# ScalarE copies of transposed keys and queries as four-byte words, and a new order of the work on all engines

## The chip, the cores and the metric

The kernel runs on the 8 cores of one Trainium2 chip. Cores 0 to 3 form one die, cores 4 to 7 the other. Each core computes its own rows; the cores exchange nothing. The metric is the device time of the slowest core in microseconds (us), as the median over runs. Engines are called by the profile's names: PE (TensorE; PEld is its weight load), DVE (VectorE), ACT (ScalarE), POOL (GpSimd), SP (the engine that issues most DMAs).

## The reference, cut to what matters

Input `x` is 2 x 1024 x 128. Two blocks follow each other.

```
# block 1: attention that keeps the 8 largest scores of each row
x = x + attn1(layernorm(x));   scores = q k^T / sqrt(128), causal
keep top_k(scores, 8), softmax over these, times v, times Wo, + bo
# block 2: works on layernorm(x) =: y
h = rms(y, n1_w)
q, k = rms over each head of 8 channels (16 heads);  v = heads(h wv)
attn = softmax(q k^T / sqrt(8), causal);  ao = (attn v) wo;  first 32 channels set to 0
y = y + ao;  xf = rms(y, n2_w)
gate: softmax over 4 experts, keep the top 2, normalise
moe = sum over experts (gelu, silu, four-layer and three-layer networks of width 256)
x = x + y + moe (first 32 channels of moe set to 0)
```

## The kernel before, in words

**Split.** Four cores share one sequence of 1024 tokens. Each core does the whole first attention (8 tiles of 128 queries), since the second needs all keys; of the second block it computes only its own 256 tokens: 32 of every 128.

**Stages.** For tile n of the first attention PE writes scores into PSUM (`scores`), DVE finds the 8 largest (`top`) and marks them (`choose`), ACT exponentiates (`exp`), DVE masks (`select`), PE transposes (`turn`), ACT copies (`takeT`), PE multiplies with the values (`av`), DVE divides and adds (`rden`, `x1`) and takes statistics (`stats`). Pairs of tiles form four groups g = 0 to 3 of the second block: `z`, `zc` (normalise), `zT`, `takez`, `kq` (keys and queries on PE), `takekq`, then `rms.5g` to `rms.5g+4` on DVE with `seed` on ACT between, `kn` (scale heads).

**Three bf16 parts.** Keys and queries are split into three bf16 parts that lie side by side in `pad`: `hi` (ACT) writes the high part, `r1` (DVE, L513) the rest, `mid` (ACT, L758) the middle part, `lo` (L518, L519) the low part; `moreh` (L525) and `more` (L891, L892) write further copies of the parts. PE transposes `pad` into PSUM as bf16 against the identity `identb`: `keyT` (8 matrices), `qT`, and `qT2` once each row's largest score is known. They are copied to SBUF by `takeK` (L530, 1024 elements of bf16 in each partition), `takeQ` (L544, 512) and `takeQ2` (L551, 256).

**Row maxima.** `m.0` to `m.21` are 22 units of score matmuls (L1223, mask L1225). `mr.0` to `mr.21` (L902) are their maximum reductions on DVE. `most` (POOL) writes the maxima into `pad` for `qT2`. `m` needs `takeQ` of its query group and `takeK` of its keys.

**Steps.** 30 steps follow: `s2` (PE, L1239, some with a mask L1244), `e2` (ACT, exponential, L780), `v2` (PE, L1254). After steps 3, 7, 21 and 29 DVE copies the sums (`sums`, L924) and PE turns them (`back`). `y.0`, `y.1` (L909, L914) are statistics of the core's own rows, for which all eight `x1` must have been collected by DMA. Then `aoT`, `proj`, `x2`, `xfT`, gate (`logits`, `win`, `weights`), expert layers (`hb` on PE, L1287; `act` on ACT), `down` (L1297) and `out` (L1055).

**Order.** `SCHEDULE` is a list of items, each a name and a number: every engine walks through it and executes its own items in that order, one instruction queue for each engine. `@b` gives the PSUM bank; a unit `m`, an `s2` and wide `scores` and `turn` take two neighbouring banks. The bank is free once the item that had it before in the list has been read: PE waits for this. `SIDE` names the engine of items that more than one engine could do (v DVE, a ACT, p POOL). `idle` items are matmuls on zeros: 30, 8, 5 and 5 of them, and the last two wait for `agg.0` and `agg.1`.

Of the kernel before, what the change touches and what calls it, by code (L numbers as in the profile page):

```python
# [165 lines left out]
idle.0@7 lower.0 root.0 ln.0 ln.1 agg.0 ln.2 ln.3 agg.1 xn.0 root.1 fold.0@2 idle.1@0 idle.2@1 idle.3@3 xn.1 xT.0@4 xn.2 takefold.0 fold.1@6 takeX.0  # L166
q.0@4 takefold.1 ln.4 ln.5 takeq.0 xn.3 xT.1@6 ln.6 ln.7 takeX.1 scores.0@2 agg.2 scores.1@0 root.2 top.0 q.1@1 choose.0 top.1 vo.0@3 takeq.1 choose.1
negm.0 negm.1 xn.4 scores.2@4 xn.5 takevo.0 xn.6 xT.2@5 exp.0 xn.7 top.2 exp.1 scores.3@3 takeX.2 select.0 negm.2 select.1 choose.2 turn.0@6 turn.1@0
bias.0 takeT.0 q.2@1 top.3 takeT.1 exp.2 choose.3 av.0@5 takeq.2 av.1@2 rden.0 negm.3 select.2 scores.4@6 rden.1 bias.1 x1.0 exp.3 x1.1 stats.0
scores.5@0 stats.1 top.4 pads.0 pads.1 select.3 scores.6@2 z.0 negm.4 choose.4 zroot.0 exp.4 top.5 values.0 turn.2@5 takeT.2 zc.0 turn.3@6 nqk.0  # L170
negm.5 takeT.3 choose.5 av.2@7 exp.5 scores.7@5 top.6 select.4 negm.6 select.5 av.3@0 choose.6 exp.6 vo.1@1 rden.2 rden.3 x1.2 x1.3 zT.0@7 top.7
takevo.1 turn.4@2 takez.0 turn.5@0 takeT.4 stats.2 negm.7 stats.3 pads.2 v.0@7 select.6 takeT.5 pads.3 kq.0@3 takeV.0 z.1 av.4@2 choose.7 zroot.1
takekq.0 exp.7 turn.6@3 zc.1 rden.4 rms.0 zT.1@1 av.5@0 takez.1 rms.1 x1.4 takeT.6 select.7 kq.1@2 seed.0 rden.5 stats.4 x1.5 turn.7@3 rms.2 takekq.1
stats.5 rms.3 z.2 rms.4 av.6@0 zroot.2 kn.0 takeT.7 rms.5 hi.0 zc.2 rms.6 av.7@7 r1.0 seed.1 rden.6 mid.0 rms.7 rms.8 moreh.0 rms.9 x1.6 kn.1 stats.6
zT.2@1 takez.2 rden.7 v.1@6 lo.0 takeV.1 kq.2@2 x1.7 hi.1 more.0 takekq.2 r1.1 keyT.0@3 moreh.1 mid.1 stats.7 keyT.1@2 rms.10 takeK.0 lo.1 v.2@1
rms.11 qT.0@4 z.3 takeV.2 more.1 zroot.3 seed.2 takeQ.0 qT.1@6 takeK.1 keyT.2@5 rms.12 kn.2 rms.13 keyT.3@3 rms.14 takeK.2 zc.3 m.0@0 takeQ.1 takeK.3
zT.3@4 mr.0 hi.2 m.1@5 takez.3 r1.2 m.2@0 moreh.2 mr.1 kq.3@7 mid.2 v.3@2 takekq.3 mr.2 lo.2 m.3@4 takeV.3 rms.15 most.0 m.4@6 more.2 most.1 rms.16
# [4 lines left out]
qT2.5@7 mr.15 v2.7 takeQ2.5 m.16@4 e2.8 heads.0 s2.8@6 mr.16 m.17@0 mr.17 s2.9@4 e2.9 m.18@6 sums.1 m.19@0 mr.18 most.7 qT2.6@2 m.20@3 takeQ2.6 mr.19
s2.10@5 e2.10 back.1@2 v2.8@7 mr.20 s2.11@0 e2.11 v2.9 v2.10 inverse.1 heads.1 s2.12@5 e2.12 s2.13@0 m.21@3 v2.11 mr.21 e2.13 s2.14@5 v2.12 e2.14
s2.15@0 e2.15 s2.16@2 s2.17@5 root.3 v2.13 e2.16 v2.14 v2.15 e2.17 s2.18@3 s2.19@1 v2.16@0 e2.18 aoT.0@6 qT2.7@5 e2.19 s2.20@3 takeQ2.7 v2.17 e2.20
v2.18 y.2 s2.21@1 takeA.0 s2.22@3 sums.2 e2.21 root.4 s2.23@5 v2.19 x2.0 e2.22 v2.20 proj.0@7 e2.23 s2.24@1 s2.25@3 x2.1 e2.24 v2.21 v2.22 v2.23 e2.25
s2.26@6 s2.27@1 x2.2 e2.26 v2.24 sums.3 v2.25 e2.27 s2.28@3 s2.29@5 e2.28 xfT.0@7 v2.26 v2.27 e2.29 v2.28 takeF.0 v2.29 act.0 back.2@2 hb.0@5 hb.1@3
inverse.2 back.3@6 heads.2 hb.2@1 inverse.3 gate.0@2 act.1 heads.3 hb.3@0 act.2 logits.0 logits.1 base.0 aoT.1@6 hb.4@2 logits.2 takeA.1 logits.3
act.3 hb.5@4 logits.4 act.4 silu.0 win.0 hb.6@5 win.1 act.5 proj.1@3 act.6 hb.7@2 win.2 x2.3 hb.8@4 win.3 act.7 x2.4 hb.9@0 silu.1 act.8 root.5
gtanh.0 hb.10@1 act.9 hb.11@7 x2.5 act.10 hb.12@3 weights.0 act.11 hb.13@5 glu.0 act.12 xfT.1@1 hb.14@6 glu.1 takeF.1 down.0@0 weights.1 act.13
weights.2 act.14 hb.15@1 weights.3 win.4 gate.1@2 weights.4 act.15 hb.16@4 logits.5 weights.5 down.1@6 logits.6 act.16 weights.6 weights.7 hb.17@7  # L190
logits.7 weights.8 hb.18@1 logits.8 hb.19@2 logits.9 out.0 gtanh.1 act.17 hb.20@5 win.5 act.18 win.6 act.19 down.2@3 win.7 weights.9 act.20 weights.10
hb.21@4 weights.11 silu.2 hb.22@7 act.21 out.1 down.3@0 act.22 win.8 out.2 hb.23@5 weights.12 silu.3 hb.24@6 out.3 act.23 weights.13 win.9 hb.25@1
weights.14 act.24 hb.26@0 weights.15 act.25 base.1 hb.27@5 weights.16 act.26 hb.28@3 weights.17 act.27 hb.29@7 glu.2 act.28 down.4@0 glu.3 act.29
# [1184 lines left out]
```

## Time and profile before

| | us |
|---|---|
| median of 3 runs | 102.62 |
| the runs | 102.49, 103.86, 102.62 |
| the profiled execution's own time | 102.22 |
| its span on the slowest core (core 7) | 100.4 |
| spans of the 8 cores | 100.0 to 100.4 |
| PE, DVE, ACT, POOL busy in the span | 93.8, 80.4, 68.2, 32.9 |

The span is the time from the first to the last instruction on the core; the execution's own time lies 1.8 us above it. Busy times are sums over records; those of PE contain the modelled end of each matmul, so PE near 100% may still have room. The granted TensorE clock is 1.000 on seven cores and 0.996 on core 6.

### The profile page before, as it was taken

The page shows a single profiled execution, that of the slowest core. Times are in us where ns is not written, and L with a number is a line of the kernel's source. Part 1 is how long each engine was busy: PE and PEld are TensorE (multiplying, and loading weights), DVE is VectorE, ACT ScalarE, POOL GpSimd, SP SyncE. Part 2 cuts the span into 40 slices and gives each one's busy share as a digit, 9 for nine tenths or more (in the row PEclk, how much of TensorE's full clock was granted, in tenths as well). Part 3 has the DMA queues.
Part 4 walks back from the last instruction along what each step waited for, and adds up shares of the span by engine and source line. Part 5 has one row for each costly group of instructions (what it writes and reads, how often), then busy time and mean ns, then how long its engine had stood idle before and what let it go on. Part 6 is the DMA issues. An engine that isn't in the chain of part 4 may idle for free.

```text
span 100.4 us, 3273 instructions; the slowest of 8 cores (100.0 to 100.4 us)
## 1 busy us (share of the span) xinstructions
PE 93.8 (93%) x1266; PEld 71.4 (71%) x1266; DVE 80.4 (80%) x256; ACT 68.2 (68%) x150; POOL 32.9 (33%) x98
## 2 busy tenths in 40 slices
...
DMA packets 2384, 4.19 MB, mean 42 GB/s; under 512 B 320, under 2 KB 1856, under 8 KB 2368
## 3 DMA queue, kind: packets, MB, share of 16 engines
...
HBM read 3.72 MB, written 0.13 MB: 38 GB/s over the span
## 4 chain that ended last, share of the span: by engine, by line
DVE 44%; PE 40%; issue 7%; DMA 4%; ACT 1%; DVEq 0%; SPq 0%
DVE mx L902 17%; PE ps L1287 9%; PE ps L1254 8%; PE ps L1239 5%; DVE repl L830 4%; DMA xs<-in_x 4%; PE ps L1223 4%; PE ps L1297 3%; DVE m L824 3%; DVE psel L838 3%; PE ps L1064 2%; DVE val L866 2%; PE ps L1154 2%; DVE st L853 2%; DVE xs L849 1%
## 5 line engine op out<-in xcount | busy, mean ns | idle before, releaser
L902 DVE TENSOR_REDUCE mx<-ps 128x1 f32<-128x768 f32 (+3 forms) x22 | 23.9, 1122 | 2.2 <-PE ps L1225 2.2
L780 ACT ACTIVATE pt<-ps 128x512 f32<-128x512 f32 (+3 forms) x30 | 19.3, 684 | 5.9 <-PE ps L1244 3.9
L1223 PE MATMUL ps<-kst,qst 64*64 64x512 bf16 (+1 forms) x96 | 13.5, 348 | 0.5 <-ACT kst L530 0.3
L1254 PE MATMUL ps<-pt,vg 128*32 128x128 f32 (+3 forms) x240 | 11.4, 301 | 0.0
L722 ACT ACTIVATE prob<-ps,negm 128x128 f32<-128x128 f32 (+7 forms) x8 | 5.8, 743 | 6.3 <-DVE repl L830 6.3
L1239 PEld LDWEIGHTS ps<-qst,kst 64*128 64x128 bf16 x240 | 5.4, 94 | 6.1 <-DVE mx L902 3.1
L1154 PE MATMUL ps<-xT,qT 128*128 128x512 f32 (+3 forms) x24 | 9.1, 502 | 0.3 <-ACT qT L709 0.2
L1169 PEld LDWEIGHTS ps<-vo,pselT 128*128 128x128 f32 x72 | 8.6, 191 | 1.0 <-issue 0.6
L1169 PE MATMUL ps<-vo,pselT 128*128 128x129 f32 x72 | 9.2, 277 | 0.0
L1239 PE MATMUL ps<-qst,kst 64*128 64x64 bf16 (+3 forms) x240 | 8.2, 196 | 0.8 <-DVE mx L902 0.8
L647 POOL CAST pad<-mx 128x8 bf16<-128x8 f32 x8 | 2.0, 251 | 20.1 <-DVE mx L902 20.1
L1225 PE MATMUL ps<-cst,identb 64*64 64x256 bf16 x64 | 8.5, 269 | 0.0
L530 ACT COPY kst<-ps 128x1024 bf16<-128x1024 bf16 x8 | 7.8, 1015 | 0.4 <-PE ps L1200 0.3
L1254 PEld LDWEIGHTS ps<-pt,vg 128*32 128x32 f32 x240 | 5.5, 109 | 2.4 <-issue 0.9
L803 ACT ACTIVATE hid<-ps 128x128 f32<-128x128 f32 x22 | 5.6, 277 | 2.0 <-PE ps L1287 1.7
L1223 PEld LDWEIGHTS ps<-kst,qst 64*64 64x64 bf16 x96 | 4.2, 105 | 3.2 <-ACT kst L530 0.7
L824 DVE MAX8 m<-ps 128x8 f32<-128x128 f32 (+7 forms) x8 | 6.1, 757 | 0.3 <-PE ps L1156 0.3
L1287 PE MATMUL ps<-xfT,w 128*128 128x128 f32 x36 | 6.0, 283 | 0.0
L830 DVE MATCH_REPLACE8 repl<-m,ps 128x128 f32<-128x128 f32 (+7 forms) x8 | 6.0, 748 | 0.0
L1116 PE MATMUL ps<-idle 128*128 128x128 bf16 x48 | 4.9, 287 | 1.0 <-DVE idle L808 1.0
L1154 PEld LDWEIGHTS ps<-xT,qT 128*128 128x128 f32 x24 | 3.9, 190 | 2.7 <-issue 2.3
L838 DVE SCALAR_TENSOR_TENSOR psel<-repl,prob 128x128 f32<-128x128 f32 (+7 forms) x8 | 5.8, 747 | 0.0
...
## 6 DMA issues: line engine op xcount, KB each, us to landing
...
```

Source lines behind the costliest of these rows:

```text
L780: nc.scalar.activation(pt[:, n % NPT, :, :, 0:wdt], two("s2", n, 2 * CH).rearrange("p (a n q) -> p a n q", a=2, n=4)[:, :, :, 0:wdt], ACT. ...
L824: v.max(m8[:, n, :], two("scores", n, P * (n + 1))).then_inc(topped, 1)
L830: v.match_replace(out=repl[:, n % 2, 0:wdt], in_to_replace=m8[:, n, :], in_values=two("scores", n, wdt), imm_value=MARK).then_inc(chosen, 1)
L838: v.scalar_tensor_tensor(out=psel[:, n % 2, 0:wdt], in0=repl[:, n % 2, 0:wdt], scalar=MARK, in1=prob[:, n % 2, 0:wdt], op0=ALU.is_equal, o ...
L902: v.tensor_reduce(mx[:, g, p:p + np_], two("m", n, np_ * keys).rearrange("p (n k) -> p n k", n=np_), AX_X, ALU.max, negate=True).then_inc( ...
L1154: last = mm(bank[:, 0:wdt], qT[:, n * P:(n + 1) * P], xT[:, k0:k0 + wdt], start=True, stop=not diag)
L1169: last = mm(bank_of(what, n)[:, 0:D + 1], pselT[:, n % 2, kb * P:(kb + 1) * P], vo[:, kb, :], start=(kb == 0), stop=(kb == n))
L1223: last = mm(both[rr, at:at + wdt], stack(g)[rr, p + i, :], kst[rr, p + i, k0:k0 + wdt], start=True, stop=not diag)
L1225: last = mm(both[rr, at + wdt - 2 * P:at + wdt], identb[rr, rr], mask_q[rr], start=False, stop=True)
L1239: last = mm(banks[:, a, i, 0:half], kst[rr, p, kb * P:(kb + 1) * P], ql, start=(i == 0), stop=not diag, skip_group_check=True)
L1254: last = mm(bank[32 * i:32 * i + 32, :, at:at + half], vg[:, kb, 4 * quad + i, :], pt[:, n % NPT, :, i, 0:half], start=first, stop=final)
L1287: last = mm(bank_of(what, n)[:, 0:P], wt, rr, start=(q == 0), stop=(q == nr - 1))
```

## The change

It has two parts.

1. **Copies as words.** The copies of transposed keys and queries read PSUM and write SBUF as f32 words, each two bf16 values: half as many elements. All of `takeQ` (4) and `takeQ2` (8) are now ACT's; before, DVE did the four `takeQ` and two of the `takeQ2`. The two `moreh` of ACT are copied as words too; those of DVE (groups 1 and 3) stay as they were. POOL builds the bf16 identity in `seedb`, and ACT copies it as words to `identb` after its table load; `scores` waits for that.
2. **Order.** `SCHEDULE` is another list: other positions on PE, DVE, ACT and POOL, and other banks. Matmuls and reductions are the same ones. The last five `idle` matmuls stand in the middle of the program, ahead of `zT.2`.

```diff
-        "takeQ": "vvvv",
-        "takeQ2": "aavaaaav",
+        "takeQ": "aaaa",
+        "takeQ2": "aaaaaaaa",
...
-m.9@5 more.3 s2.3@1 mr.8 keyT.6@0 e2.3 keyT.7@2 mr.9 takeK.6 qT.3@1 takeQ.3 takeK.7 s2.4@4 v2.2 most.5 v2.3 y.0 e2.4 m.10@0 sums.0 y.1 s2.5@6 mr.10
+s2.2@0 nqk.0 m.6@4 m.7@2 mid.1 s2.3@6 zroot.2 rms.8 rms.9 v2.0@1 takekq.2 v2.1 v2.2 v2.3 m.8@5 qT.3@4 r1.0 lo.0 more.0 rden.6 r1.1 rden.7 moreh.1
...
+        seedb = sb("seedb", [P, P], BF16)
...
-        def more_high(eng, copy, g):
+        def more_high(eng, copy, g, view):
             eng.wait_ge(hi_ready, g + 1)
             for s in (1, 2):
-                ins = copy(parts3(g, s), parts3(g, 0))
+                ins = copy(view(parts3(g, s)), view(parts3(g, 0)))
...
+        def words(ap):
+            return ap.bitcast(F32)
...
-            copy(kst[:, :, t * P:(t + 1) * P], bank_of("keyT", t).bitcast(BF16).rearrange("p (n k) -> p n k", n=PAIRS)).then_inc(side_signal("takeK", t), 1)
+            copy(words(kst[:, :, t * P:(t + 1) * P]), bank_of("keyT", t).rearrange("p (n k) -> p n k", n=PAIRS)).then_inc(side_signal("takeK", t), 1)
...
-            t4 = bank_of("qT", g).bitcast(BF16)[:, 0:PAIRS * SLOT].rearrange("p (n x) -> p n x", n=PAIRS)
-            copy(stack(g), t4).then_inc(side_signal("takeQ", g), 1)
+            t4 = bank_of("qT", g)[:, 0:PAIRS * SLOT // 2].rearrange("p (n x) -> p n x", n=PAIRS)
+            copy(words(stack(g)), t4).then_inc(side_signal("takeQ", g), 1)
...
+            act.wait_ge(const_ready, 2)
+            nc.scalar.copy(words(identb[:]), words(seedb[:])).then_inc(identb_ready, 1)
...
                     pe.wait_ge(const_ready, 3)
+                    pe.wait_ge(identb_ready, 1)
```

**Place 1: DVE, from the high parts of group 0 to those of group 1.** L513 (now L515) is `r1`, L518 and L519 (L520, L521) `lo.0`, L891 and L892 (L898, L899) `more`, L842 (L849) `rden`, L849 (L856) `x1`. Before:

```order
L513 TENSOR_TENSOR kq<-kq,pad 128x384
L842 RECIPROCAL rden<-ps 128x1
L874 TENSOR_TENSOR scr<-inv 128x48
L876 SCALAR_TENSOR_TENSOR scr<-scr,val 128x48
L878 SCALAR_TENSOR_TENSOR inv<-scr,inv 128x48
L849 SCALAR_TENSOR_TENSOR xs<-ps,rden,xq 128x128
L853 BN_STATS st<-xs 128x6
L842 RECIPROCAL rden<-ps 128x1
L518 TENSOR_TENSOR pad<-kq,pad 128x2x16x8
L519 TENSOR_TENSOR pad<-kq,pad 128x16x8
```

And now:

```order
L881 TENSOR_TENSOR scr<-inv 128x48
L883 SCALAR_TENSOR_TENSOR scr<-scr,val 128x48
L885 SCALAR_TENSOR_TENSOR inv<-scr,inv 128x48
L515 TENSOR_TENSOR kq<-kq,pad 128x384
L520 TENSOR_TENSOR pad<-kq,pad 128x2x16x8
L521 TENSOR_TENSOR pad<-kq,pad 128x16x8
L898 COPY pad<-pad 128x2x16x8
L899 COPY pad<-pad 128x16x8
```

Seven instructions stood between `r1.0` and `lo.0`; now none does, and `lo.0` needs ACT's `mid.0`, which needs `r1.0`.

**Place 2: DVE, among the reductions, from the two `moreh.3` copies (L525, L527) on.** Before:

```order
L525 COPY pad<-pad 128x3x16x8 x2
L891 COPY pad<-pad 128x2x16x8
L892 COPY pad<-pad 128x16x8
L902 TENSOR_REDUCE mx<-ps 128x1 x2
L544 COPY qst<-ps 128x8x64
L909 BN_STATS so<-xo 128x6 x2
L924 COPY avs<-ps 128x256
L914 BN_AGGR mo<-so 128x2 x2
L902 TENSOR_REDUCE mx<-ps 128x1 x4
```

And now:

```order
L527 COPY pad<-pad 128x3x16x8 x2
L909 TENSOR_REDUCE mx<-ps 128x1
L898 COPY pad<-pad 128x2x16x8
L899 COPY pad<-pad 128x16x8
L931 COPY avs<-ps 128x256
L909 TENSOR_REDUCE mx<-ps 128x1 x10
```

`sums.0` (L924, now L931) stood behind `mr.9`; now it stands ahead of `mr.7`. `takeQ.3` (L544) is gone, and `y.0`, `y.1` have moved behind `mr.19`.

**Place 3: PE, from `m.19` on.** Four L1223 (now L1231) with their mask (L1225, now L1233) are one unit `m`; L1071 with 64x64 is `qT2.6`, L1239 (L1247) an `s2`, four L1254 (L1262) a `v2`. Before:

```order
L1223 MATMUL ps<-kst,qst 64x512 x4
L1225 MATMUL ps<-cst,identb 64x256 x2
L1071 MATMUL ps<-identb,pad 64x64 x8
L1223 MATMUL ps<-kst,qst 64x512 x4
L1225 MATMUL ps<-cst,identb 64x256 x2
L1239 MATMUL ps<-qst,kst 128x128 x8
L1064 MATMUL ps<-ident,avs 128x128 x2
L1254 MATMUL ps<-pt,vg 32x256 x4
L1239 MATMUL ps<-qst,kst 128x128 x8
L1254 MATMUL ps<-pt,vg 32x256 x8
```

And now:

```order
L1231 MATMUL ps<-kst,qst 64x512 x4
L1233 MATMUL ps<-cst,identb 64x256 x2
L1247 MATMUL ps<-qst,kst 128x128 x8
L1262 MATMUL ps<-pt,vg 32x256 x4
L1247 MATMUL ps<-qst,kst 128x128 x8
L1262 MATMUL ps<-pt,vg 32x256 x4
L1231 MATMUL ps<-kst,qst 64x512 x4
L1233 MATMUL ps<-cst,identb 64x256 x2
L1071 MATMUL ps<-identb,pad 64x64 x8
```

`s2.10`, `v2.8`, `s2.11` and `v2.9` now stand between `m.19` and `m.20`; they came behind `m.20`. `m.21`, which stood behind `s2.13`, is now ahead of it.

## Rows read from the trace of the kernel before

**Rows 1.** The page: the span, and the chain that ended last by engine.

```profile
span 100.4 us, 3273 instructions; the slowest of 8 cores (100.0 to 100.4 us)
...
DVE 44%; PE 40%; issue 7%; DMA 4%; ACT 1%; DVEq 0%; SPq 0%
```

**Rows 2.** Busy time in stretches: PE, PEld, DVE, ACT, POOL, granted clock, DMA.

```profile
36.00:44.00 8.00, 6.95 (x106) 6.06 (x104) 7.68 (x28) 7.53 (x18) 4.95 (x9) 1.00 0.02 4
44.00:52.00 8.00, 7.36 (x126) 5.54 (x122) 7.76 (x15) 6.71 (x16) 2.64 (x10) 1.00 0.01 3
52.00:60.00 8.00, 7.61 (x148) 4.55 (x148) 7.25 (x16) 6.61 (x11) 3.41 (x8) 1.00 0.01 2
60.00:68.00 8.00, 7.83 (x136) 4.18 (x132) 7.80 (x14) 3.68 (x7) 0.45 (x2) 1.00 0.01 4
68.00:73.00 5.00, 4.87 (x76) 2.39 (x76) 4.97 (x9) 3.55 (x5) 0.45 (x2) 1.00 0.00 0
73.00:78.00 5.00, 5.00 (x131) 2.95 (x127) 1.37 (x3) 4.40 (x9) 1.34 (x4) 1.00 0.01 3
```

**Rows 3.** Timeline of DVE: start, duration, instruction, and idle time before it.

```profile
44.27 1.23 DVE L902 TENSOR_REDUCE mx<-ps 128x4 f32<-128x1024 f32 x1 [0.20 <-PE ps L1225]
...
52.77 1.23 DVE L902 TENSOR_REDUCE mx<-ps 128x2 f32<-128x1024 f32 x1 [0.43 <-PE ps L1225]
...
58.90 0.48 DVE L909 BATCH_NORM_STATS2 so<-xo 128x6 f32<-128x128 f32 x2
59.70 0.42 DVE L924 COPY avs<-ps 128x256 f32<-128x256 f32 x1 [0.32 <-PE ps L1254]
60.04 0.24 DVE L914 BATCH_NORM_AGGREGATE mo<-so 128x2 f32<-128x6 f32 x2
60.47 4.62 DVE L902 TENSOR_REDUCE mx<-ps 128x1 f32<-128x1024 f32 x4 [0.20 <-PE ps L1225]
...
69.22 3.49 DVE L902 TENSOR_REDUCE mx<-ps 128x1 f32<-128x1024 f32 x3
...
74.48 1.23 DVE L902 TENSOR_REDUCE mx<-ps 128x1 f32<-128x1024 f32 x1 [1.33 <-PE ps L1225]
```

**Rows 4.** Groups of DVE by shape: the copies that leave DVE.

```profile
L544 DVE COPY qst<-ps 128x512 bf16<-128x512 bf16 x4 | 1.7, 416 | 0.0
...
L551 DVE COPY qst<-ps 128x256 bf16<-128x256 bf16 x2 | 0.6, 286 | 2.7 <-PE ps L1071 2.7
```

**Rows 5.** Groups of ACT by shape: copies of bf16 and of f32.

```profile
L530 ACT COPY kst<-ps 128x1024 bf16<-128x1024 bf16 x8 | 7.8, 1015 | 0.4 <-PE ps L1200 0.3
...
L551 ACT COPY qst<-ps 128x256 bf16<-128x256 bf16 x6 | 2.2, 370 | 2.1 <-PE ps L1071 2.1
...
L525 ACT COPY pad<-pad 128x384 bf16<-128x384 bf16 x4 | 1.9, 517 | 0.0
...
L712 ACT COPY vo<-ps 128x512 f32<-128x512 f32 x2 | 1.2, 582 | 0.4 <-PE ps L1144 0.4
...
L703 ACT COPY xT<-ps 128x256 f32<-128x256 f32 x2 | 0.7, 372 | 1.5 <-PE ps L1064 1.5
```

**Rows 6.** Timeline of PE: `keyT.6` and `.7`, `v2.2` and `.3`, `m.10` and `s2.13`.

```profile
56.98 1.17 PE L1200 MATMUL ps<-identb,pad 128*128 128x128 bf16 x16
...
59.09 0.54 PE L1254 MATMUL ps<-pt,vg 128*32 128x128 f32 x16
59.70 0.62 PE L1223 MATMUL ps<-kst,qst 64*64 64x512 bf16 x4
...
73.39 0.33 PE L1239 MATMUL ps<-qst,kst 64*128 64x96 bf16 x8
```

**Rows 7.** Timeline of ACT: the exponential of step 3.

```profile
57.09 0.38 ACT L780 ACTIVATE pt<-ps 128x256 f32<-128x256 f32 x1 [0.76 <-PE ps L1244]
```

**Rows 8.** Timeline of PE at the start: `fold.0` on core 7, then on core 3.

```profile
4.15 0.74 PE L1128 MATMUL ps<-w 128*128 128x128 f32 x2
...
4.16 0.49 PE L1128 MATMUL ps<-w 128*128 128x128 f32 x2
```

More of the change, by code:

```diff
@@ L165 @@
 SCHEDULE = """
[L166 to L177, printed above, removed]
@@ L182 @@
[L182 to L193, printed above, removed]
@@ L194 @@
-out.4 down.5@5 down.6@4 out.5 down.7@0 out.6 out.7
+takefold.0 ln.0 ln.1 takeX.0 idle.0@3 agg.0 pads.0 pads.1 root.0 root.1 takeq.0 fold.0@2 idle.1@1 idle.2@4 xT.0@2 ln.2 ln.3 fold.1@3 values.0 pads.2
+q.0@2 agg.1 takefold.1 takeX.1 takeq.1 exp.0 xT.1@5 exp.1 xn.0 xn.1 xn.2 xn.3 scores.0@2 scores.1@6 root.2 q.1@1 takevo.0 vo.0@3 takeX.2 ln.4 ln.5
+ln.6 scores.2@0 ln.7 takeT.0 exp.2 agg.2 takeT.1 top.0 takeq.2 xT.2@4 negm.0 negm.1 negm.2 exp.3 choose.0 scores.3@2 exp.4 turn.0@7 turn.1@6 takeT.2
@@ new lines @@
+takeK.0 x1.6 x1.7 stats.6 stats.7 keyT.6@0 keyT.7@7 rms.10 m.9@2 more.1 takeQ.0 rms.11 qT2.2@1 qT2.3@4 m.10@6 s2.4@0 m.11@4 s2.5@2 z.3 rms.12 m.12@6
+rms.13 rms.14 s2.6@0 s2.7@2 seed.2 zc.2 zc.3 takeK.1 takeK.2 takeV.2 takeK.3 m.13@4 m.14@0 kn.1 mr.0 qT2.4@2 m.15@6 v2.4@2 v2.5 r1.2 m.16@3 takeQ.1
+mr.1 mr.2 qT2.5@1 v2.6 v2.7 rms.15 more.2 s2.8@5 rms.16 m.17@0 back.0@4 mr.3 s2.9@2 m.18@5 m.19@0 s2.10@2 v2.8@7 s2.11@5 hi.2 lo.1 v2.9 takez.3
+m.20@2 qT2.6@1 rms.17 rms.18 mid.2 rms.19 mr.4 mr.5 moreh.2 r1.3 moreh.3 s2.12@5 back.1@4 takekq.3 m.21@0 s2.13@2 s2.14@5 v2.10 v2.11 v2.12 takeV.3
@@ new lines @@
+seed.3 mr.6 more.3 takeQ2.0 takeQ2.1 s2.15@0 s2.16@5 sums.0 s2.17@3 takeK.4 takeK.5 v2.13 e2.0 takeQ.2 v2.14 v2.15 mr.7 mr.8 mr.9 mr.10 mr.11 mr.12
+mr.13 mr.14 mr.15 mr.16 sums.1 mr.17 inverse.0 heads.0 mr.18 mr.19 hi.3 e2.1 e2.2 s2.18@5 s2.19@1 mid.3 e2.3 takeQ.3 y.0 y.1 zroot.3 mr.20 mr.21
+inverse.1 heads.1 takeK.6 takeK.7 v2.16@0 v2.17 qT2.7@7 y.2 takeQ2.2 takeQ2.3 e2.4 e2.5 e2.6 e2.7 aoT.0@3 takeQ2.4 takeQ2.5 s2.20@4 s2.21@6 s2.22@1
+sums.2 e2.8 e2.9 e2.10 e2.11 v2.18 v2.19 v2.20 takeQ2.6 s2.23@5 e2.12 e2.13 e2.14 proj.0@7 x2.0 x2.1 x2.2 base.0 e2.15 e2.16 e2.17 e2.18 s2.24@1
@@ new lines @@
+s2.25@3 sums.3 v2.21 e2.19 v2.22 v2.23 logits.0 logits.1 logits.2 s2.26@5 s2.27@1 takeQ2.7 v2.24 v2.25 takeA.0 e2.20 e2.21 e2.22 e2.23 e2.24
+inverse.2 logits.3 logits.4 s2.28@3 inverse.3 xfT.0@7 s2.29@5 v2.26 v2.27 v2.28 v2.29 e2.25 e2.26 e2.27 gate.0@7 e2.28 heads.2 heads.3 weights.0
+win.0 back.2@5 hb.0@1 hb.1@4 back.3@0 win.1 win.2 hb.2@6 hb.3@7 hb.4@3 aoT.1@1 e2.29 weights.1 hb.5@0 hb.6@2 proj.1@1 takeF.0 hb.7@6 hb.8@5 act.0
+act.1 act.2 gtanh.0 hb.9@7 hb.10@3 hb.11@6 silu.0 silu.1 act.3 kn.2 hb.12@4 x2.3 hb.13@1 hb.14@5 takeA.1 act.4 act.5 act.6 act.7 down.0@3 act.8
```

29 lines of the change are left out of this document (20 added, 9 removed).

## The prediction

> **What bounds the kernel now.** I read the chain that ended last first: DVE holds 44% of it and PE 40%, ACT 1% [rows 1]. Then busy time by stretches, to see where each of the two rules [rows 2]. Up to 73 us DVE is never free for long: 7.68 of 8, 7.76, 7.25, 7.80 of 8 and 4.97 of 5. From 73 us on it drops to 1.37 of 5 while PE reads 5.00 of 5. So the program has two legs. In the first DVE must get through the row maxima; in the second PE must get through steps, experts and output. The legs join at `s2.13`, which PE starts at 73.39 [rows 6]; from there to the end of the span are 27.0 us [rows 1].
>
> The second thing to see in rows 2 is how little PE is idle in the first leg: 8.00 - 6.95, and so on, gives 1.05 + 0.64 + 0.39 + 0.17 + 0.13 = 2.38 us between 36 and 73 us. PE has work that it would do anyway. If DVE gets faster, PE can give back these 2.4 us and what is hidden in the modelled ends of its matmuls, no more. ACT is full only between 36 and 44 us (7.53 of 8) and has 4.3 us free between 60 and 68.
>
> Where DVE waits at all among the reductions, PE is late: 0.20 before the first, 0.43, then 0.32 before `sums.0` and 0.20 before the tenth [rows 3]. The last reduction waits 1.33, but nothing behind it was late.
>
> **Copies as words.** Six copies leave DVE: four of 416 ns and two of 286 [rows 4]. Four reductions in a row take 4.62 where one alone takes 1.23 [rows 3], so neighbours overlap by 0.07 to 0.1 us, and I count 0.35 and 0.22 for a copy. Before the last reductions stand five of them: 4 x 0.35 + 0.22 = 1.6 us off the DVE leg. The sixth (`takeQ2.7`) stands in the second leg, where DVE waits, and is worth nothing.
>
> ACT pays by element: 370 ns for 256 of bf16 and 372 for 256 of f32, 582 for 512, 1015 for 1024 [rows 5]. So a `takeK` of 512 words costs 0.58, not 1.02, and eight of them give 3.5 us back; `takeQ` of 256 words costs 0.37, four make 1.5; `takeQ2` of 128 words costs 0.37 - 128 x (0.582 - 0.372)/256 = 0.27, eight make 2.1 where six made 2.2; four `moreh` instructions of 192 words instead of 384 [rows 5] cost about 0.35 instead of 0.52, 0.7 less. ACT ends with 3.5 + 2.2 + 0.7 - 1.5 - 2.1 = 2.8 us less, most of it from 36 to 60 us. ACT is on 1% of the chain, so this pays only by making keys available earlier. The copy of the identity is one of 64 words between the table load and the first copy out of PSUM, where ACT waits for PE's `fold.0` at 4.15 and later [rows 8]; it is covered by that wait, and would cost its 0.2 us if the load were late.
>
> Against this stands a rule of the Trainium skill (ScalarE: Activation LUTs, Rules for kernel authors): simple elementwise work belongs on VectorE, which is up to about three times faster per element in bf16. By that rule `takeQ` would be worth 3 x 0.416 = 1.25 us on ACT, an estimate, and four would take back all that ACT gains. The rows go against it for PSUM sources: 416 ns on DVE for 512 of bf16 against 372 on ACT for the same bytes as words.
>
> **Order, up to the first reduction (44.27).** I carried DVE's items through the new list with the durations of the rows. The two copies `takeQ.0` and `.1` are gone: -0.7. The 0.20 wait goes, as `m.0` is ready earlier through the cheaper `takeK`: -0.2. Seven instructions that stood between `r1.0` and `lo.0` now stand elsewhere (place 1), so `lo.0` waits for `mid.0`, an ACT copy of 384 elements, some 0.5 [rows 5] and a handover: +0.6. The rest is some 0.2 of small waits. Sum: -0.5, bounds -1.1 (no new wait) and +0.3 (the copy `moreh.0` also in ACT's way, 2 x 0.35, and nothing else gained). The `idle` matmuls ahead of `zT.2` are five; PE does them while `zc.2` is made on POOL, so I cost them at nothing; uncovered they would be 0.3.
>
> **From the first reduction to the tenth (44.27 to 60.47).** Off: `takeQ.2`, `takeQ2.2`, `takeQ.3`, 0.35 + 0.22 + 0.35 = 0.9. Off here but back later: `y.0` and `y.1`, 0.48 + 0.24 [rows 3], less overlap, 0.65. Off: waits 0.43 + 0.32 + 0.20 = 0.95. New: `sums.0` stands ahead of `mr.7` (place 2) and needs `v2.3`, which needs `e2.3`, which stands behind `mid.3` on ACT. From the end of `mid.3`: 0.38 for the exponential [rows 7], then PE's `v2.2` and `v2.3`, 0.54 [rows 6]; DVE has one pair of short copies meanwhile. That wait I put at 0.9. Then `m.9` comes behind `keyT.6` and `.7` (1.17 [rows 6]), so the ninth reduction waits some 0.4. Sum: -0.9 - 0.65 - 0.95 + 1.3 = -1.2. With the -0.5 the tenth reduction starts at 60.47 - 1.7 = 58.8.
>
> **From there to `s2.13` (73.39).** On DVE: the three last reductions of rows 3 end at 69.22 + 3.49 = 72.7, of which `mr.20` is the last, so 12.2 after the tenth's start; plus the 0.65 of `y`, 12.9: 58.8 + 12.9 = 71.7. On PE: `m.10` starts at 59.70 and `s2.13` at 73.39, 13.7 [rows 6]. The same stretch now also holds `s2.4` (0.4, it was ahead of `m.10`) and `m.21` (0.6), but not `v2.10` (0.5), and can lose the 0.3 of idle time of rows 2: 13.9. `m.10` starts about 0.5 before its reduction, at 58.3: 72.2. So PE, not DVE, now sets `s2.13`, at 72.0 to 72.2: a gain of 1.3. That `s2.10`, `v2.8`, `s2.11`, `v2.9` are done earlier (place 3) fills PE but adds nothing to the sum; it lets ACT begin the second leg with one exponential fewer to do, for which I take 0.1.
>
> **The second leg (from `s2.13`).** The same matmuls remain, with `v2.10` in the place of `m.21`, and PE is full in it [rows 2]. The new positions of `gate.0`, `down` and `out` can only cost; `takeQ2.7` puts 0.27 on ACT. I take 0, bounds -0.3 and +0.6.
>
> **Sum.** -1.4 us. Against the profiled execution's 102.22 that is 100.8; that execution lies 0.4 below the median of 102.62, so as a median 101.2. Each part at its bounds gives -3.0 to +0.4.
>
> **Rivals.**
>
> 1. *PE gives back all its idle time.* The waits at `lo.0` and `sums.0` don't come, as ACT is less loaded, and PE runs through: -2.4 [rows 2], 100.2 as a median. For: the waits are sums of handovers in my walk, each with an error of 0.1 or so. Against: place 1 leaves nothing to cover ACT's copy. 22%.
> 2. *The gain is eaten before the join.* DVE gains 1.6, but PE at 13.9 us for the stretch from `m.10` on also meets ACT's exponentials in the order in which the banks come free, and the new waits cost another 1 us: 102.4. For: PE reads 98% busy from 60 to 68 us. 15%.
> 3. *The clock.* The last five `idle` matmuls stood ahead of `xT.0`; now PE has nothing there for about 0.5 us. The same two matmuls of `fold.0` took 0.74 on core 7 and 0.49 on core 3 [rows 8], so on core 7 the array still ran at the lower of its two levels (1.2, not 2.4 GHz) at 4 us. If it stays through the first scores, to about 12 us, PE's 6 us of work there take half as long again, +3.0, and 101.2 + 3.0 = 104.2, slower than before; it decides from the point where the level rises later than about 9 us, since half of this price eats the gain. Against: the forty-three other idle matmuls still run, and the stretch of 0.5 us is short. 5%. A rule of the Trainium skill stands behind it (TensorE: Matmul & The Clock Gate, Part 1): the engine's default state is the throttled one and sustained activity releases it. No run here shows yet which cores keep the low level for how long.
> 4. *Words are no cheaper.* If ACT paid by bytes, `takeK` would stay at 1.02 and the `takeQ` cost 0.58 each, 4 x 0.58 = 2.3 us more on ACT where it is at 7.53 of 8: DVE's 1.6 would be lost waiting for keys, about 103.1. Against: 370 and 372 ns for 256 elements of either type. 3%.
>
> My own forecast has the remaining 55%, from 100.6 to 101.9.
>
> **The numbers.** Predicted 101.2. The range of eight in ten runs from 99.9, 0.3 beyond rival 1, to 102.7, 0.3 beyond rival 2. The line of 2% (about what a measurement of this kernel tells from no change) lies at 100.57 and 104.67. Below it lies most of rival 1 and a little of my own: 0.23. Above lies rival 3 when the clock rises still later, and the tail of rival 4: 0.04. The rest, 0.73, is within 2%.
>
> **What would show it.** Right: no L551 or L544 rows on DVE; `takeK` at 0.58; the first reduction at 43.7 or 43.8; a DVE wait of 0.5 or more ahead of `sums.0`; the tenth reduction near 58.8; `s2.13` near 72.0; the stretch from there to the end as long as before. Wrong: reductions of DVE waiting for PE's masks (L1233) again and again, which means that PE ran out earlier than I think; PE idle in the expert layers; or first scores later than before, which would be the clock or the identity.

## The result, and the profile after

The changed kernel takes 99.77 us in the median (99.62 to 100.76, 4 runs) against 102.62 for the kernel before; the ratio is 0.974, with a 95% interval of 0.970 to 0.979. It is faster by 2.85 us, twice the forecast of 1.4. The median lies 0.13 us below the lower end of the range; taken by the ratio (102.62 x 0.974) it is 99.96, at that end. Its profiled execution took 99.84 us. In three of the experiments below one run of 113 to 114 us had a die at a lower granted clock, and their medians leave it out.

The span on the slowest core, and the chain by engine, against [rows 1]:

```profile
span 98.0 us, 3267 instructions; the slowest of 8 cores (96.9 to 98.0 us)
...
PE 43%; DVE 33%; POOL 7%; issue 5%; ACT 4%; DMA 4%; DVEq 1%; POOLq 0%
```

The same stretches as in [rows 2] (busy time of PE, PEld, DVE, ACT, POOL):

```profile
36.00:44.00 8.00, 7.39 (x113) 6.74 (x113) 6.67 (x27) 7.09 (x20) 5.11 (x9) 1.00 0.02 4
44.00:52.00 8.00, 7.92 (x138) 5.97 (x132) 7.93 (x15) 6.49 (x19) 3.82 (x11) 1.00 0.01 3
52.00:60.00 8.00, 7.88 (x168) 5.23 (x162) 7.90 (x13) 5.54 (x13) 2.59 (x15) 1.00 0.01 4
60.00:68.00 8.00, 7.91 (x146) 4.46 (x145) 7.97 (x12) 4.08 (x7) 0.90 (x4) 1.00 0.01 2
68.00:73.00 5.00, 5.00 (x94) 2.73 (x96) 4.65 (x9) 4.14 (x6) 0.00 (x0) 1.00 0.01 3
```

From 44 to 68 us PE and DVE are now both full. PE's idle time from 36 to 73 us fell from 2.38 to 0.90 us.

The timeline of DVE on core 6, against [rows 3] (reductions are L909, `sums` L931, `more` L898 and L899; this core's inputs came late, and it runs 0.6 us behind the median core from its first maximum search on). Reductions are counted as the items are, as in the prediction: the ninth is `mr.9`, the tenth `mr.10`:

```profile
37.66 0.42 DVE L520 TENSOR_TENSOR pad<-kq,pad 128x256 bf16<-128x256 f32 x1 [0.58 <-ACT pad L765]
...
42.41 0.21 DVE L881 TENSOR_TENSOR scr<-inv 128x48 f32<-128x48 f32 x1 [0.50 <-ACT inv L758]
...
44.09 1.21 DVE L909 TENSOR_REDUCE mx<-ps 128x4 f32<-128x1024 f32 x1
...
54.46 0.58 DVE L898 COPY pad<-pad 128x256 bf16<-128x256 bf16 x1
54.97 0.43 DVE L899 COPY pad<-pad 128x128 bf16<-128x128 bf16 x1
55.32 0.41 DVE L931 COPY avs<-ps 128x256 f32<-128x256 f32 x1
55.65 10.01 DVE L909 TENSOR_REDUCE mx<-ps 128x1 f32<-128x768 f32 x10
...
71.73 1.22 DVE L909 TENSOR_REDUCE mx<-ps 128x1 f32<-128x1024 f32 x1 [0.32 <-PE ps L1233]
```

The wait at `lo.0` is there (0.58). The one that I forecast at `sums.0` is not: its row has no bracket, and neither has the row of the ten reductions behind it.

ACT's copies by group (instructions, busy time and mean ns), against [rows 5]:

```profile
L535 ACT COPY kst<-ps 128x512 f32<-128x512 f32 x8 | 4.4, 589 | 0.5 <-PE ps L1208 0.4
L556 ACT COPY qst<-ps 128x128 f32<-128x128 f32 x8 | 1.9, 266 | 2.8 <-PE ps L1078 2.7
L549 ACT COPY qst<-ps 128x256 f32<-128x256 f32 x4 | 1.5, 379 | 1.6 <-PE ps L1078 1.5
L527 ACT COPY pad<-pad 128x192 f32<-128x192 f32 x4 | 1.2, 348 | 0.0
```

**The ruler for all that follows.** Inputs reach the cores at different times, up to 1 us apart in one execution, but from the first maximum search (`top.0`) on all cores keep the same distances. So the table gives the time between starts, median over the cores, from each kernel's profiled execution. `out.7` is the last output operation of DVE. What happens ahead of `top.0` is not in the table.

| kernel | `top.0` to `top.4` | to `mr.0` | to `mr.9` | to `mr.10` | to `e2.13` | to `out.7` | whole |
|---|---|---|---|---|---|---|---|
| before | 7.39 | 27.54 | 13.34 | 2.86 | 14.05 | 23.61 | 88.78 |
| changed | 7.82 | 26.40 | 13.46 | 0.89 | 13.61 | 23.61 | 85.79 |
| words_old_order | 7.39 | 27.54 | 13.34 | 2.72 | 14.04 | 23.61 | 88.64 |
| all_scalar_old_order | 7.39 | 27.54 | 13.49 | 2.72 | 14.05 | 23.61 | 88.78 |
| bf16_new_order | 7.81 | 27.41 | 15.55 | 1.75 | 13.67 | 23.71 | 89.90 |
| queries_on_vector_new_order | 7.80 | 27.16 | 13.64 | 2.24 | 13.62 | 23.60 | 88.07 |
| new_until_reduction_ten_then_old | 7.82 | 26.40 | 13.46 | 2.05 | 14.24 | 23.61 | 87.57 |
| old_until_reduction_ten_then_new | 7.38 | 27.55 | 13.49 | 2.73 | 13.62 | 23.61 | 88.37 |
| old_until_first_reduction_then_new | 7.37 | 27.56 | 13.57 | 0.89 | 13.62 | 23.61 | 86.61 |
| last_reduction_after_s213 | 7.81 | 26.40 | 13.46 | 0.89 | 13.47 | 24.55 | 86.60 |
| row_statistics_back | 7.82 | 26.40 | 13.46 | 1.55 | 13.58 | 23.60 | 86.42 |
| values_later | 9.16 | 26.40 | 13.46 | 0.89 | 13.62 | 23.60 | 87.14 |
| work_into_lo_wait | 7.82 | 26.52 | 13.46 | 0.89 | 13.62 | 23.61 | 85.91 |
| values_in_gap | 7.84 | 27.02 | 13.46 | 0.89 | 13.62 | 23.60 | 86.43 |

### The profile page after: what moved, and what is told of

Its sections match the earlier page's. It is cut to its first block, busy times and chain, and to the rows that moved or that the text cites. A ratio compares the mean times of both kernels' runs of the same rounds, so it can differ in the third digit from the quotient of the medians.

```text
span 98.0 us, 3267 instructions; the slowest of 8 cores (96.9 to 98.0 us)
## 1 busy us (share of the span) xinstructions
PE 92.4 (94%) x1266; PEld 71.7 (73%) x1266; DVE 79.2 (81%) x250; ACT 65.1 (66%) x157; POOL 32.1 (33%) x98
## 4 chain that ended last, share of the span: by engine, by line
PE 43%; DVE 33%; POOL 7%; issue 5%; ACT 4%; DMA 4%; DVEq 1%; POOLq 0%
PE ps L1295 9%; PE ps L1262 8%; DVE mx L909 7%; PE ps L1231 6%; PE ps L1247 5%; DVE m L831 5%; DVE repl L837 5%; DVE psel L845 5%; DMA xs<-in_x 4%; PE ps L1305 4%; PE ps L1071 2%; PE ps L1208 2%; PE ps L1233 2%; DVE tmp L496 2%; DVE tmp L490 2%
## 5 line engine op out<-in xcount | busy, mean ns | idle before, releaser
L909 DVE TENSOR_REDUCE mx<-ps 128x1 f32<-128x768 f32 (+3 forms) x22 | 23.7, 1116 | 0.4 <-PE ps L1233 0.3
L1231 PE MATMUL ps<-kst,qst 64*64 64x512 bf16 (+1 forms) x96 | 13.5, 349 | 0.0
L1262 PE MATMUL ps<-pt,vg 128*32 128x128 f32 (+3 forms) x240 | 10.3, 299 | 0.0
L1247 PEld LDWEIGHTS ps<-qst,kst 64*128 64x128 bf16 x240 | 5.4, 94 | 4.6 <-issue 1.4
L1247 PE MATMUL ps<-qst,kst 64*128 64x64 bf16 (+3 forms) x240 | 8.4, 196 | 0.2
L1233 PE MATMUL ps<-cst,identb 64*64 64x256 bf16 x64 | 8.4, 269 | 0.0
L1262 PEld LDWEIGHTS ps<-pt,vg 128*32 128x32 f32 x240 | 5.9, 109 | 1.9 <-ACT qst L556 0.2
L1231 PEld LDWEIGHTS ps<-kst,qst 64*64 64x64 bf16 x96 | 4.2, 105 | 3.1 <-issue 0.5
L736 ACT COPY pselT<-ps 128x128 f32<-128x128 f32 (+7 forms) x8 | 5.0, 641 | 1.9 <-PE ps L1170 1.8
L644 POOL TENSOR_SCALAR negm<-m 128x1 f32<-128x1 f32 x8 | 2.8, 352 | 9.0 <-DVE m L831 8.7
```

Of the source, the lines that this page charges most:

```text
L909: v.tensor_reduce(mx[:, g, p:p + np_], two("m", n, np_ * keys).rearrange("p (n k) -> p n k", n=np_), AX_X, ALU.max, negate=True).then_inc( ...
L1231: last = mm(both[rr, at:at + wdt], stack(g)[rr, p + i, :], kst[rr, p + i, k0:k0 + wdt], start=True, stop=not diag)
L1233: last = mm(both[rr, at + wdt - 2 * P:at + wdt], identb[rr, rr], mask_q[rr], start=False, stop=True)
L1247: last = mm(banks[:, a, i, 0:half], kst[rr, p, kb * P:(kb + 1) * P], ql, start=(i == 0), stop=not diag, skip_group_check=True)
L1262: last = mm(bank[32 * i:32 * i + 32, :, at:at + half], vg[:, kb, 4 * quad + i, :], pt[:, n % NPT, :, i, 0:half], start=first, stop=final)
```

## Experiments: words, side and order apart

In all experiments reductions are L919 or L908, their mask L1243 or L1232, and the changed kernel is the base if nothing else is said.

**Words only.** The kernel before with ScalarE's copies as words.

```diff
+copy(words(kst[:, :, t * P:(t + 1) * P]), bank_of("keyT", t)...)   # ACT only; the order and SIDE of before
```

> The order and the sides of the kernel before, with ScalarE's key, query and moreh copies as four-byte words; VectorE keeps its six query copies. Theory R (relief of VectorE: the gain of 2.85 us comes from VectorE's queue, which loses 2.2 us of copies between 36 and 72 us, and ScalarE's words only make room for them): VectorE's queue is untouched here, so at most the 0.5 us ahead of the first reduction goes, 102.2 us. Theory O (the gain is the new order's): 102.6 us, no change. Theory W (the shorter copies of ScalarE themselves, which TensorE waits for, are the gain): 101.0 us or less.

Measured: 102.41 us against 102.50, ratio 1.001 (0.998 to 1.004). ACT is busy 6.42 us instead of 7.53 between 36 and 44 us, and the table shows the same times to 0.01 us but for 0.14 ahead of `mr.10`. Cheaper copies on ACT are worth nothing by themselves; theory W falls.

**Words, and all copies on ACT, in the old order.**

```diff
-        "takeQ": "vvvv",
-        "takeQ2": "aavaaaav",
+        "takeQ": "aaaa",
+        "takeQ2": "aaaaaaaa",
```

> As the kernel with words in the old order, and the six query copies moved to ScalarE at their old places in the order. Theory R: about 2.2 us less work in VectorE's queue up to the last reduction, most of it found again, 100.8 us (tenth reduction 1.7 us earlier than in the kernel before, s2.13 2 us earlier). Theory O: 102.4 us, the new order is what makes use of it. Theory W: as the kernel before it, 101 us.

Measured: 102.54 us against 102.50, ratio 0.999 (0.996 to 1.003). That refutes theory R, which was my own: five copies leave DVE ahead of the last reduction, and in the old order nothing comes earlier. The timeline of DVE (core 5) shows where they went:

```profile
44.10 1.23 DVE L919 TENSOR_REDUCE mx<-ps 128x4 f32<-128x1024 f32 x1 [0.55 <-PE ps L1243]
...
52.60 1.23 DVE L919 TENSOR_REDUCE mx<-ps 128x2 f32<-128x1024 f32 x1 [0.96 <-PE ps L1243]
...
59.67 0.42 DVE L941 COPY avs<-ps 128x256 f32<-128x256 f32 x1 [0.74 <-PE ps L1272]
```

The waits of [rows 3] at the same places were 0.20, 0.43 and 0.32. They grew by 0.35, 0.53 and 0.42, so at these places the copies had stood in time that DVE would have waited for PE. The second wait shows why PE is late. PE's timeline around it (L1257 is `s2.0`, L1241 the matmuls of `m.5`):

```profile
51.34 0.40 PE L1257 MATMUL ps<-qst,kst 64*128 64x128 bf16 x8 [0.35 <-DVE mx L919]
...
51.72 0.41 PE L1241 MATMUL ps<-kst,qst 64*64 64x512 bf16 x2
```

`s2.0@6` takes the banks that `m.4@6` had. So it waits for the reduction `mr.4`, and `m.5` stands behind it in PE's queue: DVE reduces `m.4`, then PE does `s2.0` and `m.5`, then DVE may go on. That is a loop in series, whatever else DVE has to do. The new list has `m.4@6` and `s2.0@4`; bank 4 was read by `mr.3`, one reduction earlier. This pair of banks was not changed by itself in a run, so that it is what the new order frees is argued from the trace and not shown, and how much of the gain is its own stays open.

**The new order with two-byte copies.**

```diff
-            copy(words(stack(g)), t4).then_inc(side_signal("takeQ", g), 1)
+            copy(stack(g), t4).then_inc(side_signal("takeQ", g), 1)   # and takeK, takeQ2, moreh alike
```

> The changed kernel with all of ScalarE's copies of keys and queries and the two moreh copies in two-byte elements again (takeK 1.015 us, takeQ about 0.67, takeQ2 0.37, moreh's pair about 0.95). ScalarE gets some 2.0 us more in the stretch of 36 to 44 us, in which it is busy 7.09 of 8, and 5.5 us more in all. Theory R: ScalarE becomes the bound ahead of the first reduction, the last reduction comes 1.5 to 2.5 us later, 101.8 us. Theory O: order alone is the gain, ScalarE's idle time takes the longer copies, 100.3 us.

Measured: 103.77 us against 102.50, ratio 1.015 (1.010 to 1.020), 1.5% slower than before and 4.0 us slower than the change. Both theories were too low. DVE now waits for ACT in turn; its timeline on core 2:

```profile
43.04 0.21 DVE L880 TENSOR_TENSOR scr<-inv 128x48 f32<-128x48 f32 x1 [1.07 <-ACT inv L757]
...
46.92 0.56 DVE L514 TENSOR_TENSOR kq<-kq,pad 128x384 f32<-128x384 f32 x1 [0.71 <-ACT pad L761]
...
55.63 0.56 DVE L514 TENSOR_TENSOR kq<-kq,pad 128x384 f32<-128x384 f32 x1 [0.60 <-ACT pad L761]
```

**The new order with the query copies on DVE.** At places in DVE's queue like the old ones, `takeQ.3` and `takeQ2.2` between `mr.9` and `mr.10`.

```diff
+        "takeQ": "vvvv",
+        "takeQ2": "aavaaaav",
```

> The changed kernel with words on ScalarE, but the four takeQ and takeQ2.2 and takeQ2.7 back on VectorE in two-byte elements, at places in its queue like the old ones. Theory R: VectorE's queue gets 4 x 0.416 + 0.286 = 1.95 us back ahead of the last reduction (takeQ2.7 lies behind it), the last reduction and the end come 1.7 to 2 us later, 101.6 us. Theory O: 100.2 us at most.

Measured: 101.96 us against 102.50, ratio 0.995 (0.993 to 0.996). The size is that of theory R (2.2 us), but it isn't the copies' length alone: between `mr.9` and `mr.10` the table has 1.35 us more, and the two copies there are worth about 0.6. The rest is PE, which waits for `takeQ.3` (timeline of PE, core 5), and DVE's `mr.10` in its turn, which waits 0.76 for PE:

```profile
59.75 0.31 PE L1088 MATMUL ps<-identb,pad 64*64 64x64 bf16 x8 [1.26 <-DVE qst L555]
```

So, by the table, the six copies on DVE cost nothing in the old order and 2.3 us in the new one, and words are worth 0.1 us in the old order and 4.1 in the new. The copies' half of the change gives nothing without the new order, and the new order with two-byte copies is slower than before. The new order with neither half of the copies, two-byte and with DVE's six, was not run.

## Experiments: which stretch of the order

**New until the tenth reduction, then old; the complement; old until the first reduction, then new.** Every engine's list is cut at the named items.

```diff
+all engines: new list up to mr.9, m.9, takeK.7; then the rest of the old list (qT2.2@6, qT2.3@7)
```

> All copies on ScalarE as words. The new order of every engine up to the ninth-index reduction (mr.9, m.9, takeK.7), the old order for all that follows (only qT2.2 and qT2.3, which the old order has earlier, get free banks). The runs before this showed that words and the moved copies without the new order give nothing. Theory M (the middle: the order of 44 to 58 us is what turns VectorE's freed 2.2 us into time, 1.85 of the 2.7 us): mr.10 near 58 us instead of 60.3, and the end 2.0 us earlier than before, 100.5 us. Theory P (piecewise: any one stage alone gives nothing, because the next stage of the old order waits for PE or ScalarE anyway): 102.3 us.

> The complement: the old order up to mr.9, qT.3 and takeK.7, the new one behind it, all copies on ScalarE as words. mr.9 then starts at 57.6 us as in the old order. Theory M: the stage behind it is worth the rest, 0.9 us at most (0.35 to 0.6 us between mr.10 and e2.13, and the 0.5 us that y.0 and y.1 no longer take ahead of mr.10), 101.6 us, less what the seam costs (m.10 waits for sums.0 to free bank 7, about 0.3 us). Theory P: 102.4 us or more.

> The old order up to m.0, takeK.3 and the last operation of VectorE ahead of the first reduction, the new order behind it, all copies on ScalarE as words. The start in the old order puts the first reduction at 44.13 us instead of 43.52. Theory S (stages add up, each stage's gain is its own): the whole gain less these 0.6 us, 100.4 us. Theory P: the new start is needed to have the data ready, 101.5 us or more.

Measured: 101.50 us (ratio 0.988, 0.981 to 0.996), 102.10 (0.994, 0.992 to 0.997) and 100.35 (0.976, 0.969 to 0.983), against 102.57. Theory M asked 2.0 us of the first and got 1.1, and 1.0 of the second and got 0.5; theory P, which asked almost nothing of either, missed too; theory S hit the third (100.4). By the table most stretches keep their own time under another beginning. The start of the new order is worth 0.7 us from `top.0` to `mr.0` (7.39 + 27.54 = 34.93 before, 7.82 + 26.40 = 34.22 now), the last stretch to `e2.13` 0.4, and the middle 1.8. Only the step from `mr.9` to `mr.10` needs both sides: 2.86 before, 2.05 with the new order ahead of it alone, 2.73 with the new order behind it alone, 0.89 with both.

**The row statistics back in the middle.**

```diff
+... mr.9 y.0 y.1 mr.10 ...
```

> The changed kernel with y.0 and y.1 (0.72 us of VectorE by the trace of before) ahead of the reduction mr.10 again, where the old order had them. Theory V (from the first reduction to m.20 VectorE's queue is the bound of the changed kernel: its windows read 7.93, 7.90 and 7.97 of 8): s2.13 and the end come 0.65 us later, 100.4 us. Theory T (TensorE is the bound, 7.92, 7.88 and 7.91 of 8, and VectorE has as much slack as the bank order gives): 99.9 us at most.

Measured: 100.81 us against 102.70, ratio 0.977 (0.970 to 0.984), 1.0 us above the change; its four runs lie 0.7 apart. In the table `mr.9` to `mr.10` grows from 0.89 to 1.55, and the end is 0.63 later. In this step DVE's work counts in full, as theory V has it. The stretch from `mr.10` on stays as long (13.58 against 13.61), though DVE has that work less in it: there DVE is not the bound.

**The last reduction's matmuls behind `s2.13`.**

```diff
-s2.12@5 back.1@4 m.21@0 s2.13@2
+s2.12@5 back.1@4 s2.13@2 m.21@0
```

> The changed kernel with one step of TensorE moved: the last reduction's matmuls (m.21, 0.66 us) stand behind the exponentials' matmuls s2.13 instead of ahead of them, as in the old order. Theory A (the stretch from s2.13 on is paced by ScalarE's exponentials, whose chain e2.12, e2.13 has 0.34 us of idle time there because s2.13 comes late): that idle time closes, every later exponential is 0.3 us earlier, 99.5 us. Theory T (TensorE, which is full in this stretch, paces it): no change, 99.8 us. If heads.1 or the last reduction were what the end waits for: 100.1 us.

Measured: 100.39 us against 102.57, ratio 0.977 (0.969 to 0.984): 0.8 us longer in the table, and all theories miss. `s2.13@2` takes banks 2 and 3, which `m.20@2` had, and so waits for `mr.20` (PE, core 3):

```profile
71.42 0.34 PE L1257 MATMUL ps<-qst,kst 64*128 64x96 bf16 x8 [0.45 <-DVE mx L919]
```

`e2.13` came only 0.14 earlier: the 0.6 us of `m.21` no longer stand ahead of it, but the 0.45 of wait does. From `e2.13` on everything takes 0.94 longer. 0.6 of this is `m.21`, which now stands in the second leg; the other 0.3 stay open. PE sets the second leg, and a step moved into it costs at least its length.

## Experiments: the waits that were left

**Work into the wait at `lo.0`.**

```diff
-r1.0 lo.0 more.0 rden.6 r1.1 rden.7 moreh.1 x1.6 x1.7 stats.6 stats.7
+r1.0 rden.6 x1.6 stats.6 lo.0 more.0 r1.1 rden.7 moreh.1 x1.7 stats.7
```

> The changed kernel with rden.6, x1.6 and stats.6 (0.65 us of VectorE) between r1.0 and lo.0, where VectorE waits 0.58 us for mid.0. Theory D (VectorE's queue sets the first reduction): the wait closes and the first reduction is 0.3 to 0.5 us earlier unless ScalarE's seed.2 (a wait of 0.50 further down) or m.0 takes its place: 99.4 us. Theory E (the wait was slack, the next thing waits for seed.2 and for takeK and takeQ on ScalarE anyway): the wait ahead of L881 grows by as much, the first reduction stays at 43.5, 99.8 us.

Measured: 99.89 us against 102.70, ratio 0.969 (0.963 to 0.975), no gain. The wait at `lo.0` is gone, and others stand further down (DVE, core 4):

```profile
39.06 0.56 DVE L514 TENSOR_TENSOR kq<-kq,pad 128x384 f32<-128x384 f32 x1 [0.19 <-ACT pad L772]
...
40.96 0.55 DVE L883 TENSOR_REDUCE val<-sq 128x48 f32<-128x384 f32 x1 [0.30 <-ACT kq L763]
...
42.50 0.21 DVE L891 TENSOR_TENSOR scr<-inv 128x48 f32<-128x48 f32 x1 [0.50 <-ACT inv L768]
```

The path here comes from POOL's `kn.1` and ACT's `hi.1` and runs through `r1.1`, then `mid.1` and `takekq.2` on ACT and `seed.2`; it is not DVE's queue ahead of `r1.1` that sets it. Theory E holds, though the waits that grew are other ones than it named.

**POOL's memset away from DVE's first operations.** In the changed kernel `xn.2` and `xn.3` (L490) take 1.54 us together on core 6, where `xn.0` and `xn.1` take 0.60. POOL fills `vg` (`values.0`) at the same time, and behind it come the small memsets of `pads.2`:

```profile
7.17 0.95 POOL L624 MEMSET vg<- 128x1024 f32 x1
...
7.26 1.54 DVE L490 TENSOR_SCALAR tmp<-xs,mv,sm 128x128 f32<-128x128 f32 x2 [0.46 <-POOL sm L587]
...
8.06 0.45 POOL L619 MEMSET pad<- 128x112 f32 x3
...
8.50 0.15 POOL L621 MEMSET pad<- 128x64 bf16 x1
```

```diff
-root.0 root.1 values.0 pads.2 root.2 negm.0 negm.1 negm.2 bias.0 negm.3 ...
+root.0 root.1 root.2 negm.0 negm.1 negm.2 values.0 pads.2 bias.0 negm.3 ...
```

> The changed kernel with POOL's memset of 128x1024 (values.0, 0.95 us) and pads.2 behind negm.2 instead of ahead of root.2, so that they no longer run beside VectorE's xn.2 and xn.3. Theory C (POOL's memset slows VectorE's work in SBUF beside it): xn.2 and xn.3 take 0.65 us together again instead of 1.54, TensorE's 0.45 us of waiting ahead of xT.1 goes, and the first scores are 0.4 us earlier; of that a part of 0 to 0.4 us reaches the end, 99.5 us. Theory N (xn.2 and xn.3 are long for another reason, such as waiting for data): they stay at 1.5 us, 99.8 us.

Measured: 100.68 us against 102.70, ratio 0.977 (0.972 to 0.983), 0.9 us slower than the change. The mechanism was right, the place was wrong (DVE and POOL, core 0):

```profile
6.38 0.60 DVE L489 TENSOR_SCALAR tmp<-xs,mv,sm 128x128 f32<-128x128 f32 x2 [0.46 <-POOL sm L597]
...
12.30 0.95 POOL L634 MEMSET vg<- 128x1024 f32 x1
...
16.45 0.61 DVE L866 SCALAR_TENSOR_TENSOR xs<-ps,rden,xq 128x128 f32<-128x128 f32 x2 [1.67 <-POOL xq L676]
```

`xn.2` and `xn.3` are back at 0.60, and from DVE's first operation (`ln.0`) to `top.0` the median core needs 5.18 us instead of 5.60. But `bias.0` stands behind the memset now, and DVE waits 1.67 us for it: `top.0` to `top.4` grows by 1.34.

**The memset in a gap of POOL.**

```diff
+... negm.5 bias.1 zroot.0 negm.6 values.0 pads.2 negm.7 ...
```

> The changed kernel with values.0 and pads.2 behind negm.6, where POOL is idle from 23.64 to 27.36 us and VectorE reads PSUM (the run before, with both behind negm.2, put them in front of bias.0 and made VectorE wait 1.67 us for the biased rows). Theory C (contention was the whole price, and the first stage is a chain that carries it): xn.2 and xn.3 take 0.60 us, the first four top operations come 0.33 us earlier, top.4 0.4 us or more, and the end 0.3 to 0.6 us, 99.35 us. Theory N (the first stage has slack somewhere up to r1.0, as the wait of 0.58 us ahead of lo.0 had): the first scores are earlier, the first reduction and the end are not, 99.8 us.

Measured: 99.96 us against 102.50, ratio 0.973 (0.969 to 0.977), no better than the change. The 0.42 us ahead of `top.0` are won here too (5.18), but the price moved with the memset: `zc.0` takes 1.31 us on core 0, where it took 0.60 at 23.50 in the changed kernel.

```profile
23.48 1.31 DVE L495 TENSOR_SCALAR tmp<-xs,mv,zr 128x128 f32<-128x128 f32 x2
...
23.67 1.04 POOL L634 MEMSET vg<- 128x1024 f32 x1
```

The table shows 0.62 us more between `top.4` and `mr.0`, which leaves a loss of 0.2. None of the twelve kernels beats the changed one; a version better than both was not found.

## Why the prediction was wrong in size

The gain was forecast at 1.4 us and came out at 2.9 by the spans (the median core, 100.3 to 97.4). Of the 1.5 that were missing, 0.65 lie in the stretch from the first to the tenth reduction and 0.6 at the join of the two legs; the other stretches were off by 0.15 or less.

**Durations: right.** 589, 379 and 266 ns and 348 for `moreh` against 580, 370, 270 and 350; ACT is busy 3.1 us less, forecast 2.8. Rival 4 is out. (Its 103.1 was no sum of its terms: 1.6 us lost from 101.2 give 102.8.) The 1.25 us that I had estimated for `takeQ` by a rule of the Trainium skill (ScalarE: Activation LUTs, Rules for kernel authors) measured 0.38.

**The clock (rival 3): out.** The granted clock of the changed kernel reads 1.000 or 0.998 on every core, and 1.00 on cores 6 and 7 in each stretch of the first 12 us. But it also reads 1.00 in the kernel before on core 7 from 4 to 5 us, where `fold.0` took 0.74. So these rows do not show that this was the clock, as I had read it; why `fold.0` was longer there stays open.

**Up to the first reduction: the sum near, by luck.** Forecast -0.5, measured -0.6. The wait at `lo.0`, charged with 0.6, came with 0.58, but work_into_lo_wait shows it to be slack: filled with work, it brings the first reduction no earlier. The 0.7 credited for the two copies has no value of its own: moving them gives 0.0 in the old order (27.54 in both kernels) and 0.76 in the new one (27.16 against 26.40). From `top.0` on the start of the order is worth 0.7. Ahead of `top.0` POOL's memsets cost 0.4, which I had not seen.

**First to tenth reduction: mis-sized, -1.2 forecast, -1.85 measured.** The failing term is the new waits, +1.3. None came at `sums.0` (forecast 0.9), and 0.18 ahead of the ninth (forecast 0.4; starts 1.04 apart for a reduction of 0.86). I had let DVE do only "one pair of short copies" between `mid.3` and `sums.0`. By the timelines `e2.3` starts at 54.06, and DVE is busy with `mr.6` from 53.61 and with `more.3` until 55.40, so `v2.3` is done in time (`sums.0` starts at 55.32, the copies overlapping). The four `v2` on PE:

```profile
53.87 1.29 PE L1262 MATMUL ps<-pt,vg 128*32 128x256 f32 x32
```

They end at 55.16. But `more.3` took 1.01 us instead of 0.40, beside POOL, which I had not foreseen. At 0.40 DVE would have come to `sums.0` at about 54.8, so a wait of some 0.4 us, an estimate from these rows, is hidden in the slow copies; the forecast of 0.9 is still too high by half. And what I credited to the copies (0.9) belongs to copies and order together: in the old order all_scalar_old_order has 16.21 from `mr.0` to `mr.10` where before has 16.20.

**Tenth reduction to `s2.13`: right.** PE needs 13.9 us from `m.10`, as forecast (57.68 to 71.62 on core 6), and PE sets it: row_statistics_back took DVE's 0.7 us out of this stretch, and it stayed as long.

```profile
57.68 0.62 PE L1231 MATMUL ps<-kst,qst 64*64 64x512 bf16 x4
...
71.62 0.34 PE L1247 MATMUL ps<-qst,kst 64*128 64x96 bf16 x8
```

**The second leg: the term "one exponential fewer", 0.1, was 0.7.** ACT's exponential `e2.13` on core 6, and the three from `e2.12` on of the kernel before on core 7:

```profile
72.06 1.42 ACT L787 ACTIVATE pt<-ps 128x768 f32<-128x768 f32 x2 [0.34 <-PE ps L1252]
```

```profile
73.60 2.33 ACT L780 ACTIVATE pt<-ps 128x1024 f32<-128x1024 f32 x3 [0.36 <-PE ps L1244]
```

Before, `s2.13` started at 73.39 [rows 6] and its exponential only at about 74.5, behind `e2.12`, which takes 0.9 of the 2.33; now 0.44 us lie between them instead of 1.1. From `e2.13` on both kernels need 23.61 us. So the leg itself was rightly put at zero, but I set its start at PE's `s2.13` where ACT's queue still held it.

**Rival 1** (100.2 us, all of PE's idle time given back, without the new waits) came nearest in time, not in mechanism. The wait at `lo.0` came, and 0.90 of PE's 2.38 us remained; 1.5 us were given back, and 0.7 at the join was no idle time of PE. Where the rest of the 2.9 us lies on PE was not worked out.

What the prediction could not see from the profile of before is the interaction. It walked DVE's items through the new list, copies and order in one go, and its own rivals never asked what either half does alone.
